# Banded attention: four buffers for transposed probabilities and a new order of work on four engines

## The diff under test

The buffer of the transposed probabilities gets four places in place of two, so that VectorE's copy of pair k waits for `values` of pair k - 4 and not k - 2. TensorE's order is written anew: `probs_T` 0 and 1, 2 and 3, 6 and 7 stand next to each other, as do `values` 0 and 1, 2 and 3; `values` 5, 6 and 7 of a tile come in one run in the next round, and `scores` 0 of the next tile ahead of them at the end of the round. The lists of ScalarE, VectorE and GpSimd are reordered with it. No instruction is added to a tile and none is taken away.

```diff
 WINDOW_ORDER = [
-    ("scores", 0, 0), ("x", 0, 1), ("scores", 1, 0), ("out", 0, -1), ("probs_T", 0, 0), ("q", 0, 1), ("scores", 2, 0), ("q", 1, 1),
-    ("probs_T", 1, 0), ("values", 0, 0), ("k", 0, 1), ("scores", 3, 0), ("k", 1, 1), ("probs_T", 2, 0), ("values", 1, 0), ("xn_T", 0, -1),
-    ("probs_T", 3, 0), ("v", 0, 1), ("values", 2, 0), ("gate", 0, -1), ("probs_T", 4, 0), ("q_T", 0, 1), ("values", 3, 0), ("probs_T", 5, 0),
-    ("q_T", 1, 1), ("probs_T", 6, 0), ("values", 4, 0), ("k_T", 0, 1), ("values", 5, 0), ("probs_T", 7, 0), ("k_T", 1, 1), ("values", 6, 0),
-    ("values", 7, 0), ("v", 1, 1),
+    ("values", 5, -1), ("values", 6, -1), ("values", 7, -1), ("v", 1, 0), ("scores", 1, 0), ("out", 0, -1), ("scores", 2, 0), ("q", 0, 1),
+    ("probs_T", 0, 0), ("probs_T", 1, 0), ("q", 1, 1), ("scores", 3, 0), ("k", 0, 1), ("probs_T", 2, 0), ("probs_T", 3, 0), ("k", 1, 1),
+    ("values", 0, 0), ("values", 1, 0), ("xn_T", 0, -1), ("values", 2, 0), ("values", 3, 0), ("v", 0, 1), ("probs_T", 4, 0), ("q_T", 0, 1),
+    ("gate", 0, -1), ("probs_T", 5, 0), ("q_T", 1, 1), ("values", 4, 0), ("k_T", 0, 1), ("probs_T", 6, 0), ("probs_T", 7, 0), ("k_T", 1, 1),
+    ("scores", 0, 1), ("x", 0, 2),
 ]
 WINDOW_SCALAR_ORDER = [
-    ("exp", 0, 0), ("exp", 1, 0), ("exp", 2, 0), ("exp", 3, 0), ("exp", 4, 0), ("q", 0, 1), ("q", 1, 1), ("k", 0, 1), ("exp", 5, 0), ("k", 1, 1),
-    ("xn_T", 0, -1), ("exp", 6, 0), ("v", 0, 1), ("exp", 7, 0), ("high", 0, 0), ("gate_exp", 0, -1), ("k_T", 0, 1), ("k_T", 1, 1), ("high", 1, 0),
-    ("v", 1, 1), ("x", 0, 2),
+    ("v", 1, 0), ("exp", 1, 0), ("exp", 2, 0), ("exp", 3, 0), ("q", 0, 1), ("exp", 4, 0), ("q", 1, 1), ("k", 0, 1), ("exp", 5, 0), ("k", 1, 1),
+    ("xn_T", 0, -1), ("exp", 6, 0), ("v", 0, 1), ("high", 0, 0), ("exp", 7, 0), ("k_T", 0, 1), ("k_T", 1, 1), ("x", 0, 2), ("exp", 0, 1),
+    ("high", 1, 0), ("gate_exp", 0, -1),
 ]
 WINDOW_VECTOR_ORDER = [
-    ("probs_T", 6, -1), ("probs_T", 7, -1), ("rest", 1, -1), ("biased", 0, 0), ("x", 0, 1), ("biased", 1, 0), ("inverse", 0, 0), ("biased", 2, 0),
-    ("gate_end", 0, -2), ("biased", 3, 0), ("inverse", 1, 0), ("out", 0, -1), ("y_stats", 0, -1), ("probs_T", 0, 0), ("x_stats", 0, 2),
-    ("inverse", 2, 0), ("x_mean", 0, 2), ("q", 0, 1), ("y_mean", 0, -1), ("x_var", 0, 2), ("biased", 4, 0), ("q", 1, 1), ("y_var", 0, -1),
-    ("probs_T", 1, 0), ("inverse", 3, 0), ("biased", 5, 0), ("x_normed", 0, 2), ("inverse", 4, 0), ("k", 0, 1), ("y_normed", 0, -1), ("k", 1, 1),
-    ("probs_T", 2, 0), ("biased", 6, 0), ("mean", 0, 1), ("probs_T", 3, 0), ("biased", 7, 0), ("inverse", 5, 0), ("gate", 0, -1),
-    ("inverse", 6, 0), ("probs_T", 4, 0), ("q_T", 0, 1), ("inverse", 7, 0), ("rest", 0, 0), ("q_T", 1, 1), ("probs_T", 5, 0),
+    ("q_T", 0, 0), ("rest", 0, -1), ("gate", 0, -2), ("inverse", 7, -1), ("q_T", 1, 0), ("x_stats", 0, 2), ("probs_T", 5, -1), ("probs_T", 6, -1),
+    ("probs_T", 7, -1), ("biased", 0, 0), ("x", 0, 1), ("rest", 1, -1), ("biased", 1, 0), ("biased", 2, 0), ("x_mean", 0, 2), ("biased", 3, 0),
+    ("inverse", 0, 0), ("x_var", 0, 2), ("inverse", 1, 0), ("out", 0, -1), ("y_stats", 0, -1), ("biased", 4, 0), ("y_mean", 0, -1),
+    ("y_var", 0, -1), ("q", 0, 1), ("probs_T", 0, 0), ("probs_T", 1, 0), ("inverse", 2, 0), ("q", 1, 1), ("inverse", 3, 0), ("gate_end", 0, -2),
+    ("biased", 5, 0), ("k", 0, 1), ("inverse", 4, 0), ("y_normed", 0, -1), ("probs_T", 2, 0), ("k", 1, 1), ("probs_T", 3, 0), ("inverse", 5, 0),
+    ("biased", 6, 0), ("mean", 0, 1), ("x_normed", 0, 2), ("biased", 7, 0), ("probs_T", 4, 0), ("inverse", 6, 0),
 ]
 WINDOW_POOL_ORDER = [
-    ("divide", 0, 0), ("divide", 1, 0), ("divide", 2, 0), ("x_pow", 0, 2), ("y_pow", 0, -1), ("divide", 3, 0), ("divide", 4, 0), ("pow", 0, 1),
-    ("normed", 0, 1), ("divide", 5, 0), ("divide", 6, 0), ("normed", 1, 1), ("divide", 7, 0),
+    ("normed", 1, 0), ("divide", 6, -1), ("divide", 7, -1), ("divide", 0, 0), ("divide", 1, 0), ("y_pow", 0, -1), ("divide", 2, 0),
+    ("divide", 3, 0), ("divide", 4, 0), ("x_pow", 0, 2), ("divide", 5, 0), ("pow", 0, 1), ("normed", 0, 1),
 ]
...
+    TURNS = 4
...
-        probT = s.sb("probT", [P, 2, 2, 2, P])
+        probT = s.sb("probT", [P, TURNS, 2, 2, P])
...
-                                                      probT[:, k % 2, r, c, :], start=(c == lo), stop=(c == 1), skip_group_check=True)
+                                                      probT[:, k % TURNS, r, c, :], start=(c == lo), stop=(c == 1), skip_group_check=True)
...
                         dve.wait_ge(transposed, 8 * w + k + 1)
-                        reach(dve, valued, 8 * w + k - 1)
-                        nc.vector.tensor_copy(probT[:, k % 2, :, lo:, :], ps_p[k % 2][:, :, lo:, :]).then_inc(copied, 1)
+                        reach(dve, valued, 8 * w + k + 1 - TURNS)
+                        nc.vector.tensor_copy(probT[:, k % TURNS, :, lo:, :], ps_p[k % 2][:, :, lo:, :]).then_inc(copied, 1)
```

## The program it belongs to

```python
def banded(x):                       # x: (8, 512, 256), layer-normed
    q = rmsnorm(x @ wq.T, q_gamma)   # 1024 channels: 16 heads of 64
    k = rmsnorm(x @ wk.T, k_gamma)
    v = x @ wv.T
    scores = einsum('bhqd,bhkd->bhqk', q, k) / 8 + slopes * (j - i)
    scores = where((j > i) | (j < i - 128), -1e9, scores)
    attn = softmax(scores)
    return einsum('bhqk,bhkd->bhqd', attn, v).reshape(...) @ wo.T
x = x + banded(layernorm(x))
# the next block's layernorm and its gate (softmax over 16 experts) follow
```

## Where the time went without the edit

| what | value |
|---|---|
| median of three runs | 3750.69 us (3747.32 to 3763.75) |
| the profiled execution | 3757.48 us, span 3755.7 us |
| mean granted TensorE clock, whole span | 0.964 |
| banded attention, 2430 to 2900 us: TensorE busy | 447.64 of 470 us, granted clock 0.99 |
| the same stretch: VectorE, ScalarE, GpSimd busy | 304.54, 234.47, 180.93 us |
| one round, from the first q matmul at 2460.01 us to that of the next tile at 2488.58 us | 28.57 us |
| TensorE waits between 2380 and 2692 us, longest entry | "issue" before `scores`: 6.2 us, 3 times, longest 2.2 us |
| second entry | `values` on the copy of VectorE: 2.8 us, 3 times |

### Its profile

One profiled execution on the slowest core, in us unless ns is written; L12 is line 12 of the kernel. 1 busy time (PEld: TensorE's weight loads), 2 busy tenths in 40 slices (PEclk: granted clock), 3 DMA queues, 4 the chain that ended last, 5 costly groups with the idle time before them and its releaser, 6 DMA issues. The chain is left out here.

```text
span 3755.7 us, 92006 instructions
## 1 busy us (share of the span) xinstructions
PE 3502.7 (93%) x32996; PEld 2695.3 (72%) x32996; DVE 2412.5 (64%) x5317; ACT 1810.0 (48%) x3730; POOL 1191.9 (32%) x1135
## 2 busy tenths in 40 slices
PE   6999999999998799999995999999999798999998
PEld 3666666666665678888884777667667587888887
DVE  3666766766766666676753666666666566676664
ACT  1665665665665234444442554455455433444443
POOL 0222222222222262332321433334333345233332
PEclk7999999999999899999996999999999899999999
DMA  4566565565554323443422000000000123343441
GB/s 157 164 175 165 162 181 156 164 173 166 170 161 129 133 78 126 134 115 108 134 57 80 17 18 21 19 21 18 18 19 21 59 98 111 112 124 111 123 122 30
DMA packets 348611, 389.79 MB, mean 104 GB/s; under 512 B 155313, under 2 KB 292145, under 8 KB 334769
## 3 DMA queue, kind: packets, MB, share of 16 engines
q1 hardware_dynamic: 323634, 350.92, 29.9%
q0 software_dynamic: 24576, 33.57, 5.4%
HBM read 246.70 MB, written 137.69 MB: 102 GB/s over the span
## 5 line engine op out<-in xcount | busy, mean ns | idle before, releaser
L2335 POOL TENSOR_TENSOR a_below<-a_probT,a_upper 128x512 f32<-128x512 f32 x128 | 164.0, 1282 | 739.0 <-DVE a_probT L2535 548.3
L1431 POOL TENSOR_TENSOR b_prob<-b_prob,b_rinv 128x512 f32<-128x512 f32 (+1 forms) x256 | 237.9, 934 | 382.0 <-DVE b_rinv L1492 381.8
L2270 ACT ACTIVATE a_prob<-a_ps_s,a_low 128x512 f32<-128x512 f32 x512 | 318.6, 692 | 53.5 <-DVE a_low L2555 53.2
L2119 PE MATMUL a_ps_p<-a_ident,a_prob 128*128 128x128 f32 x2048 | 315.1, 287 | 13.2 <-ACT a_band L2247 9.2
L2555 DVE TENSOR_REDUCE a_low<-a_ps_s 128x2 f32<-128x1024 f32 x256 | 313.4, 1224 | 8.8
L1369 ACT ACTIVATE b_prob<-b_score,b_low 128x256 f32<-128x256 f32 (+1 forms) x512 | 241.6, 474 | 124.6 <-DVE b_low L1487 122.7
L2119 PEld LDWEIGHTS a_ps_p<-a_ident,a_prob 128*128 128x128 f32 x2048 | 221.5, 143 | 101.4 <-issue 75.6
L2243 ACT COPY a_probT<-a_ps_p 128x512 f32<-128x512 f32 x352 | 195.3, 590 | 170.5 <-PE a_ps_p L2119 169.9
L197 ACT ACTIVATE g_gelu<-g_ps_g 128x512 f32<-128x512 f32 x160 | 95.7, 598 | 360.5 <-PE g_ps_u L171 360.5
L197 ACT ACTIVATE f_gelu<-f_ps_g 128x512 f32<-128x512 f32 x160 | 95.7, 598 | 360.5 <-PE f_ps_u L171 360.5
L213 DVE TENSOR_TENSOR f_raw<-f_gelu,f_ps_u 128x512 f32<-128x512 f32 x160 | 109.9, 687 | 189.1 <-ACT f_gelu L197 188.5
(11 more groups left out here) (409 smaller groups left out, 10238.4 us busy)
## 6 DMA issues: line engine op xcount, KB each, us to landing
a_win<-band SPq DMA_DIRECT2D x128, 384.0 KB, 5.8
prob<-a_prob SPq DMA_DIRECT2D x128, 384.0 KB, 3.4
shift<-a_gbias SPq DMA_DIRECT2D x64, 256.0 KB, 2.1
a_shifted<-shift SPq DMA_DIRECT2D x256, 64.0 KB, 2.1
a_bins<-prob SPq DMA_DIRECT2D x128, 128.0 KB, 3.6
f_gT<-in_WgT SPq DMA_DIRECT2D x16, 1024.0 KB, 5.5
f_uT<-in_WuT SPq DMA_DIRECT2D x16, 1024.0 KB, 6.3
f_dT<-in_WdT SPq DMA_DIRECT2D x16, 1024.0 KB, 4.9
```

The lines of the kernel that those rows point to most:

```text
L1431: nc.gpsimd.tensor_tensor(part, part, by_row, ALU.mult).then_inc(divided, 1)
L2119: last = nc.tensor.transpose(bank[:, c * P:(c + 1) * P], prob[:, t % 2, h, 32 + c * P:32 + (c + 1) * P], ident[:, :])
L2270: nc.scalar.activation(prob[:, t % 2, h, 32:32 + T], ps_s[pair][:, r, :], ACT.Exp, bias=low[:, h:h + 1]).then_inc(exped, 1)
L2335: nc.gpsimd.tensor_tensor(below[:, t % 2, :, :], probT[:, t % 2, :, t * P:(t + 1) * P], upper[:, :].unsqueeze(1).to_broadcast([P, HG, P]), ...
```

## Timing with the edit

Run time went up by 1.2%.

The changed kernel takes 3797.65 us (median, 3797.39 to 3802.08) against 3752.02 us of the kernel before in the same comparison: slower, ratio 1.0118 (95% interval 1.0099 to 1.0137). The forecast was 3734 us. The profiled execution has a span of 3800.3 us, 44.6 more than the one before.

A forecast was written before the change was run, and what follows sets the result against it. TensorE was taken to bound the banded attention (busy 447.64 of 470 us). Seams saving 19 to 30 us, against about 10 us of waits, gave net 17 us less: 3734 us, between 3716 and 3756.

The forecast's parts named there:

- 0.3 us a round for waits: Banded attention: shorter distances from producer to consumer add waits of 0.3 us a round, about 10 us in all.
- The seams: TensorE's round in banded attention: 27 runs of one kind become 21, saving 0.6 to 0.95 us a round, 19 to 30 us.
- The wait for `normed`: Way from the last k half over `mean`, `pow`, `normed` to `q_T` 0: about as tight, within 0.3 us a round.
- The named threat: `exp` 7 behind `v` 0 and `high` 0 on ScalarE: chain of about 4 us against 3.7 us before `probs_T` 7.
- the other side: Both chains end last every round, 0.8 us each: 26 us more, about 3776 us; slower by over 0.5%: chance 0.15.

## Afterwards

### Why the prediction was wrong

The main cause of the loss is two costs of nearly the same size: dearer turns of the loop, and a wait of `q_T` 0 for `normed` in every round. With only the cut of the round moved back to where the kernel before had it, the kernel took 3777.82 us (ratio 1.0059) instead of 3797.65 (1.0118). With only the chain to `q_T` 0 cut (`normed` multiplies by a constant, waits for no `pow` and stands ahead of `divide` 5; the root mean square division is left out) it took 3777.36 us (1.0062). With both it took 3757.33 us (1.0006), as the kernel before (3756.57 in that comparison). So two steps of the prediction failed: its sum had no term for the turns, worth some 20 us, and its 0.3 us a round for waits was too small, as one wait alone came to 0.86 us.

**The seams: saved, at the lower end.** The forecast was that six fewer changes between kinds of matmul save 0.6 to 0.95 us of a round of 28.57 us. The joined pair of `values` took 1.02 us, as forecast, and in the kernel with both costs removed a round of the same matmuls was 0.57 us shorter than before once its two listed waits (0.58 us) are taken off, just below the range.

**The turns of the loop: not in the sum.** The prediction counted a round as if it had no ends, and so put a term at nothing without a reason. Moving `values` 5 to 7 and `scores` 0 across the boundary also moved the place where each engine jumps back, and VectorE is silent there for 2.53 us. Before, TensorE waited up to 1.0 us for VectorE at the turn and had its own stop of 1.9 to 2.2 us. Now VectorE's list begins with the copy of `q_T` 0, which the very next section needs: TensorE waits 2.15 us, and then 3.43 us in its own turn, where only two short transposes of x stand ahead and not the six long matmuls of v 1. After these stops the granted clock was 0.55 over 7 us and 0.60 over 7.5 us (near the lower of its two levels, 1.2 of 2.4 GHz), against 0.68 over 4 us before; it was down once more, to 0.72 over 12 us, in the next sequence's first tile. The Trainium skill, TensorE: Matmul & The Clock Gate, section What's actually happening, says that the default clock is the throttled one and that activity of the engine releases it; the trace agrees, with 1.00 in the 29 us before the stops. Counted between starts of x four tiles apart, a sequence inside the loop cost 4.68 us more than one outside it before (119.37 and 114.69), and 9.53 after (127.67 and 118.14). That is 4.85 us more, four times, against the 20 us that moving the cut brought. How much of it is the stops and how much the clock behind them, no run separated.

**The wait for `normed`: named, and much too small.** The prediction called the way over `mean`, `pow` and `normed` "about as tight" and put 0.3 us a round on all such waits. `q_T` 0 alone waited 0.86 us in a plain round, 27.7 us in 32 waits. From the end of the last k half TensorE came to `q_T` 0 after 4.66 us before and 4.46 after, while the chain up to the end of `normed` grew from 4.51 to 5.17 us: `divide` 5 was put ahead of `pow` on GpSimd, and it holds not only `pow` but also `mean` on VectorE, 644 ns instead of 156. The Trainium skill, SBUF — State Buffer, section SBUF: two separate sides, states that a VectorE operation with two inputs in SBUF and a GpSimd operation that reads SBUF lock each other out for a whole instruction; the trace agrees, as `mean` ends 0.02 us behind the division. With `divide` 5 put behind `normed` 0 the chain took 4.6 to 4.7 us and the kernel 3787.16 us, some 10 of the 20, though the intervals of the two ratios overlap (1.0063 to 1.0121, and 1.0099 to 1.0137 for the change).

**The saving was given back to the shared bank.** Every section q, k, v, q_T, k_T takes its turn in one PSUM bank, and some of the `values` blocks between them hid the copies out of it. In the kernel before, a `values` and a `probs_T` block, 1.08 us from start to start, stood between `q_T` 0 and `q_T` 1 (which starts at 2475.91 us), and there was no wait:

```profile
2474.27 0.63 PE L1252 MATMUL b_ps_w<-b_ident,b_normed 128*128 128x128 f32 x4
2474.83 0.66 PE L1329 MATMUL b_ps_o<-b_probT,b_v 128*64 128x128 f32 x8
2475.42 0.66 PE L1318 MATMUL b_ps_p<-b_ident,b_prob 128*128 128x128 f32 x4
```

In the new order only `probs_T` 5 stands there in a plain round, 0.60 us, and `q_T` 1 waits 0.34 us. With both costs removed, `q_T` 0 still waited 9.2 us in all for the v copy, and `q_T` 1 10.5 us for that of `q_T` 0. That those waits and the seams cancel is read from the trace (a plain round took 28.58 us, 28.57 before); no run separated them.

**The named threat did not come.** The exponential of pair 7 behind `v` and `high` on ScalarE was expected to hold up `probs_T` 7; TensorE's plain rounds show no wait there. The time forecast for the other side, 3776 us, put this chain and the one to `normed` at 0.8 us each: the second came, at 0.86 us, the first did not, and the turns were missing there as well.

### What to carry to other kernels

When an order is laid out anew inside a loop, the place of the cut is part of the change: look at what each engine does first and last in its body, keep what another engine needs at once (here the copy of `q_T` 0) away from the jump, and add the clock lost behind a stop. Before joining short blocks to save seams, ask what they hid; here one stood between two users of one bank. A chain over two engines is as long as what stands ahead of it in either queue, a tiny operation included.

### What was not expected of the hardware

- At the turn of the loop VectorE stood still for 2.4 to 2.5 us (after) and TensorE for 1.9 to 2.2 us (before) or 3.1 to 3.4 us (after) without any wait in the profile. From the start of TensorE's last block to its first matmul in the new turn it was 3.7 us before (2510.40 to 2514.08), 3.9 after (2529.66 to 2533.53) and 4.1 with the cut moved back (2522.66 to 2526.74), as if the jump ran beside that block and a longer one hid more of it; no run varied that block alone. The traces show what moved meanwhile: within TensorE's stop of 3.43 us (view of 2530.1 to 2533.5 us) the core's DMA carried a single packet, of instructions, 0.02 MB. It starts at 2530.66 us, 2.9 us ahead of the first matmul of the new turn. In the kernel before, the packet of that queue at 2511.05 us is 3.0 us ahead of that matmul, and with the cut moved back the one at 2523.70 us is 3.0 us ahead. So the stops go with a fetch of instructions; that the fetch is the whole of them is not shown.
- A VectorE operation on 128x2 numbers took 644 ns beside a division on GpSimd and 156 ns without it.
- A stop at the turn was not followed by a lower clock every time: with both costs removed TensorE stopped 2.31 us up to 2499.63, and the granted clock was 1.00 from 2499 to 2503 us, where the kernel before had 0.68 behind 2.01 us.
